# A row pitch 256 bytes larger for the adjacency blocks of a graph layer

**Profile.** How to read it: one execution, slowest core, us unless ns; L and a number is a source line. 1 busy time by engine, 2 the same in 40 slices (tenths; PEclk the granted TensorE clock), 3 DMA queues, 4 the chain that set the end, 5 groups by cost and what they waited for, 6 DMA issues and landing times.

```text
span 181.6 us, 2409 instructions; the slowest of 8 cores (179.2 to 181.6 us)
## 1 busy us (share of the span) xinstructions
PE 170.1 (94%) x899; PEld 142.9 (79%) x899; DVE 139.3 (77%) x136; ACT 111.9 (62%) x113; POOL 0.2 (0%) x4
## 2 busy tenths in 40 slices
PE   6549599999999999999999999999999999999993
PEld 4538498897777887788888888888888888888882
DVE  3375397876799669628969979698888997988591
ACT  3081589746973765664756565666767676687730
POOL 0000000000000000000000000000000000000000
PEclk9987969999999999699999999999999999999999
DMA  6999999999999999999999999999999999999812
GB/s 188 240 324 319 326 346 333 328 330 343 336 336 334 339 331 338 349 342 328 346 322 321 332 351 343 321 354 333 342 327 294 359 347 331 327 334 316 283 60 83
DMA packets 10123, 56.90 MB, mean 313 GB/s; under 512 B 1136, under 2 KB 1648, under 8 KB 6400
## 3 DMA queue, kind: packets, MB, share of 16 engines
q1 hardware_dynamic: 10112, 56.76, 94.1%
HBM read 56.11 MB, written 0.64 MB: 313 GB/s over the span
## 4 chain that ended last, share of the span: by engine, by line
PE 83%; DMA 8%; ACT 2%; SPq 2%; DVE 2%; issue 1%; ACTq 0%
PE sums L448 71%; PE h_ps L441 9%; DMA a_ring<-adj_blocks 8%; ACT high_ring L316 2%; PE sums L512 1%; DVE low_ring L374 1%; PE sums L517 1%; SPq L285 1%; PE aux L478 1%; SPq L275 1%; DVE h_low L366 0%; SPq L289 0%; SPq L288 0%; DVE xo L383 0%; SPq L287 0%
## 5 line engine op out<-in xcount | busy, mean ns | idle before, releaser
L374 DVE TENSOR_TENSOR low_ring<-a_ring,high_ring 128x1250 fp32r<-128x1250 f32 (+3 forms) x81 | 111.2, 1407 | 20.1 <-ACT high_ring L316 19.7
L316 ACT ACTIVATE high_ring<-a_ring 128x1250 fp32r<-128x1250 f32 (+3 forms) x81 | 94.6, 1205 | 46.2 <-DMA a_ring<-adj_blocks 45.5
L448 PE MATMUL sums<-high_ring,h_high 128*128 128x512 f32 (+1 forms) x234 | 61.0, 367 | 4.7 <-ACT high_ring L316 4.7
L448 PE MATMUL sums<-low_ring,h_high 128*128 128x512 f32 (+1 forms) x234 | 59.6, 363 | 0.3 <-DVE low_ring L374 0.3
L448 PE MATMUL sums<-high_ring,h_low 128*128 128x512 f32 (+1 forms) x234 | 59.2, 360 | 0.0
L448 PEld LDWEIGHTS sums<-high_ring,h_high 128*128 128x128 f32 x234 | 39.4, 194 | 12.1 <-issue 5.9
L448 PEld LDWEIGHTS sums<-low_ring,h_high 128*128 128x128 f32 x234 | 39.1, 194 | 8.6 <-DVE low_ring L374 1.6
L448 PEld LDWEIGHTS sums<-high_ring,h_low 128*128 128x128 f32 x234 | 39.0, 193 | 7.2
L359 DVE TENSOR_TENSOR h_sum<-h_ps,first 128x768 f32<-128x768 f32 x13 | 12.4, 954 | 10.2 <-PE h_ps L441 10.1
L441 PE MATMUL h_ps<-first,item_ring 128*128 128x128 f32 x144 | 19.2, 287 | 0.0
L441 PEld LDWEIGHTS h_ps<-first,item_ring 128*128 128x128 f32 x144 | 18.2, 203 | 0.6
(11 more groups left out here) (24 smaller groups left out, 19.4 us busy)
## 6 DMA issues: line engine op xcount, KB each, us to landing
a_ring<-adj_blocks SPq DMA_DIRECT2D x29, 1250.0 KB, 19.5
a_ring<-adj_blocks SPq DMA_DIRECT2D x14, 625.0 KB, 9.1
item_ring<-item_groups SPq DMA_DIRECT2D x12, 384.0 KB, 19.8
a_ring<-adj_blocks SPq DMA_DIRECT2D x6, 512.0 KB, 6.7
xr<-x_rows SPq DMA_DIRECT2D x1, 640.0 KB, 6.1
first<-first_cols SPq DMA_DIRECT2D x1, 512.0 KB, 3.8
out<-xo SPq DMA_DIRECT2D x2, 256.0 KB, 2.1
a_ring<-adj_blocks SPq DMA_DIRECT2D x1, 339.0 KB, 5.9
```

The costliest lines, as they stand in the source:

```text
L316: nc.scalar.activation(ring(high_ring, HIGH_UNITS, i), raw(i), ACT.Copy).then_inc(high_done, 1)
L374: nc.vector.tensor_tensor(ring(low_ring, LOW_UNITS, i), raw(i), ring(high_ring, HIGH_UNITS, i).bitcast(F32), ALU.subtract).then_inc(low_do ...
L448: return nc.tensor.matmul(sums[b][:, 0:WIDTHS[b]], weights[:, at:at + HID], moving[:, lo:hi], start=start, stop=stop)
```

**Starting point.**

- measured, median: 183.62 us
- profiled execution, span of its slowest core: 181.6 us (cores 179.2 to 181.6)
- PE busy: 170.1 us, 94%
- DVE busy: 139.3 us, 77%
- ACT busy: 111.9 us, 62%
- DMA, share of 16 engines: 94.1%
- HBM read: 56.11 MB, 313 GB/s over the span

**Reference program.**

```python
def _L0_gnn_ref(user_feat, item_feat, adj, W_item, b_item, W_user, b_user):
    h = item_feat @ W_item.T + b_item          # (10000, 128)
    b = user_feat @ W_user.T + b_user
    return jax.nn.relu(adj @ h + b)            # adj: (10000, 10000) float32

h = jnp.maximum(_layernorm(x, axis=-1), 0.0)
x = x + _L0_gnn_ref(h, item_feat, adj, W_item, b_item, W_user, b_user)
```

**Change tried.**

`pitch` rounds the columns of a load up to a multiple of 64 elements, as before, and adds 64 more, in the layout on the host and in the source address of the transfer alike. A pair of 2500 columns goes from 10240 to 10496 bytes between rows, a single tile of 1250 columns from 5120 to 5376, a piece of 1024 columns from 4096 to 4352. The blocks follow each other, so each block starts 32 KiB further behind the one ahead of it.

```diff
 def pitch(cols):
-    return -(-cols // 64) * 64
+    return -(-cols // 64) * 64 + 64
```

**Effect.** Run time stayed within half a per cent, up by 0.3%.

Over 20 runs of each kernel the median went from 183.38 us to 183.71 us; the ratio is 1.003, with a 95% interval of 1.0017 to 1.0044. That is a small loss and a real one: +0.33 us on the medians. Runs in which the cores of a die show a lower granted clock and take longer, as one of 199.7 us with the change, are left out of all ratios and means.

A forecast was written before the change was run, and what follows sets the result against it. Transfers were taken to bound the kernel until about 52.7 us, then TensorE alone. Removed 0, added 0 and rate change 0 (within about 1%) gave 183.6 us, range 182.4 to 185.0.

The forecast's parts named there:

- A change of spacing was not felt, so the rate stays: Adjacency transfers: 329 to 339 GB/s with rows 10240 bytes apart, 339 at 5120, so new spacing should leave the rate.
- Until about 52 us transfers set the pace: Before 52.7 us adjacency transfers pace the kernel, TensorE waiting 4.7 us for rounding; 1% of rate is worth 0.5 us.
- The rest is absorbed: After 52.7 us TensorE alone paces; 1% of rate, 1 us over 100 us, disappears in 6 us of slack.
- The strongest way to the other side: Adjacency row starts off 512-byte boundaries cost extra accesses, 2.5% of rate, 1.3 us early: 184.9 us; slower chance 0.24.
- no change: Whole kernel: time within 0.3% of before, given a chance of 0.51.
- rate change 0: Adjacency transfers: term of the sum saying memory answers the moved rows at the same rate, within about 1%.

**Why the prediction missed a small loss.**

**The main cause.** At the new addresses the adjacency transfers finish later, though their mean rate in the pair stage is no lower. Shown by a pair of kernels whose TensorE work was cut (one of the three products left out and most of a second) until the transfers set the pace: moving the rows 256 bytes further apart raised the mean span of the eight cores over all runs (the "mean core" below) from 178.50 to 179.19 us, with an error of 0.16 from the scatter between runs, and the slowest core from 181.54 to 181.96 us. With at most 8 tiles outstanding in place of 12 it raised the mean core from 180.69 to 181.54 us. In the full kernel the slowest core lost 0.33 us (183.38 to 183.71). That the memory answers some rows more slowly is the likely reason; the traces do not show it row by row.

**"A change of spacing was not felt, so the rate stays": this step failed.** It compared 10240-byte with 5120-byte spacing and found 329 to 339 GB/s at both. That said nothing of 10496 or 5376. It was also the wrong measure. A piece can be used when the last of the 16 increments of its transfer's semaphore has come, and GB/s is the mean of all 16 DMA engines. From 80 to 140 us the change moved 336.9 GB/s, more than the 333.8 and 335.1 in two profiles of before. But the first of the 16 parts of the last pair came at 132.6 us (134.2 and 133.7 before) and the last at 138.6 us (138.1 and 137.6; 137.8 to 138.3 in three other kernels with the old rows), so the time between them grew from 3.9 to 6.1 us, while their mean stayed, 135.6 us against 136.2 and 135.5. Some parts were served sooner, and the last one, for which the kernel waits, later. When the kernel narrows its window from 12 tiles to 6, the rate shows it: from 150 to 160 us the change moves 312.8 GB/s and before 329.4 (324.8 in the second profile), and from 145 to 150 us, by the durations of all packets, its engines were busy 97% of the time (94% with rows 512 bytes further apart) against 100% in both profiles of the kernel before. That fits quick engines with nothing left that they may fetch, though no run tried the narrowing by itself, and a kernel with the old rows and only a longer buffer moved 318.1 GB/s there too. In the full kernel it cost nothing in the profile: the last load landed at 173.2 us, against 173.4 and 172.8 before. The loss does not need the wide spread: with 8 tiles outstanding it was 3.8 and 4.0 us for old and new rows, and the new rows still cost 0.85 us on the mean core, with an error of 0.18.

**"Until about 52 us transfers set the pace": right, and a part of the loss may lie there.** The first pair was complete at 19.78 us before (19.89 in a second profile of the same kernel) and at 20.06 after; TensorE was busy for 38.3 (38.5) and 37.9 of the 40 us from 20 to 60; the product with the user weights (line 517) began at 57.53 (57.50) and 57.84 us, each the mean of eight cores in one profile, with an error of 0.2 on that last difference. It began later still with rows 512 and 1024 bytes further apart, at 58.09 and 57.90 us, and, where TensorE's work was cut, at 56.29 against 55.94. But with 8 tiles outstanding it began no later with the new rows than with the old, 57.57 and 57.70 us, and those rows cost 0.85 us; there TensorE idled 0.5 us from 60 to 170 us against 0.2. So where on the way the time is lost is not settled.

**"The rest is absorbed": right for this profile, with little to spare.** From 60 to 170 us TensorE idled 0.2 us before (0.1 in the second profile) and 0.1 us after. But with rows 512 bytes further apart it idled 0.6 us there, and the kernel took 184.49 us, 1.0081 of before. The kernel with TensorE's work cut takes 181.5 us, so the reserve is under 2 us.

**The strongest way to the other side: the direction came, its reason did not.** It was that starts off a 512-byte boundary cost an access per row, 184.9 us. Rows 512 bytes further apart all start on such a boundary and cost more, not less. Rows 1024 bytes further apart start on multiples of 1024 bytes, as before, and took 184.45 us, 1.0065. Nor does the amount of padding set the cost, since 1024 bytes did not cost more than 512.

**The granted clock is not the cause.** In the profiles, half clock for 3.4 us, behind the products of the last 16 items (line 512), struck five of eight cores after the change and one before, which alone makes the cores look later: 3.4 us at half speed cost such a core an estimated 1.7 us, about 0.9 us in the mean of the eight, as much as the whole difference between the two profiles (181.1 and 180.3 us). In the second profile of the kernel before it struck two, and over all runs the mean granted clock was 0.9855 with the change and 0.9836 to 0.9846 before, no lower. Which core meets this stretch differs from run to run.

**The time.** 183.6 us was forecast and 183.71 measured; that they are so close is partly luck, since the forecast stood on 183.62 us from 3 runs and the kernel before took 183.38 in the median of 20. The size of the movement was within what was called no change, but it is beyond its interval, and its side was missed. The term of the sum that failed is "rate change 0": what the new rows do to the transfers measured +0.33 us on the slowest core, about 0.6 us on the mean core.

**What stays open.** Which property of the addresses counts was not found. Rows untouched but blocks moved apart cost 0.31 us on the mean core (error 0.11), and a buffer lengthened behind everything that is read cost 0.24 us there (error 0.09), while the change cost about 0.6 us (180.92 against 180.26 to 180.37 of the kernel before in other series). So something like half of it may be due to where other data lie, and the rest to the distance of the rows. That split is a subtraction of runs with errors of about 0.1 us, not a proof, and by the slowest core the kernel with only the blocks apart is as slow as the change, 1.003 of before. Every kernel with wider rows also moved the blocks, so no run shows the distance of the rows alone. Which engine is last, and at which part of the memory, the trace does not tell. The Trainium skill, in "DMA: Bandwidth & Descriptors", section "Latency and other measured facts", reports that row pitches of megabytes slow transfers and that padding them by 4 KiB brings the rate back while 192 bytes do not. Pitches here are some 10 KB, and every padding tried, 256 to 1024 bytes, slowed the kernel. The same page of the Trainium skill, section "How a descriptor splits into AXI transactions", has a descriptor that starts on a multiple of 256 bytes split into 256-byte transactions with one leftover; by that old and new rows are split alike, and the 0.4% that the transfers lost would come from something else. No trace here shows that split.

**What to carry to other kernels.**

A kernel that moves over 330 GB/s per core on all eight cores can react to where its rows lie, by 0.3 to 0.8% here; don't pad a pitch without a measured reason, and measure it in a copy of the kernel whose compute is cut until transfers set the pace. Where a transfer is split over many engines, read when its last part lands and not the mean GB/s: here the mean was 336.9 GB/s against 333.8 and 335.1 while the last part came later. For effects of half a per cent, compare the mean of all cores over many runs; TensorE ended within 0.1 us of the same time in the two slowest cores here.

**What the runs showed of the hardware.**

A buffer that grew by 1.70 MB that nobody reads changed the time of the mean core by 0.24 us with an error of 0.09, so the place of the other tensors in memory may be part of a kernel's time. The 16 increments of one transfer's semaphore came 4 to 7 us apart at 138 us when 12 tiles might be outstanding, and 3.8 to 4.0 us apart with 8. The median packet of 10000 bytes takes 376 ns in every run, and the mean is 467 to 474 ns: what differs between profiles is the slow tail and not the usual packet, and two profiles of one kernel already differ by 3.6 ns (471.8 and 468.2). Three short products with 17 rows of weights, 2.36 us in all, were followed by 3.4 us at half clock in some cores and not in others.
